# Rearranging TensorE and VectorE work in the scan loop of a fused decoder layer, and the variance of its second norm

## The chip, the cores and the metric

The kernel runs on the 8 cores of one Trainium2 chip, each on its own 128 tokens. A time is the device time of one execution, in microseconds (us): that of the slowest core, with what lies around its span. Lower is better.

## The reference, cut to what matters

One decoder layer with three parts, each followed by a layer norm: a Mamba block (a state recurrence over the sequence for 512 channels times 16 states), an attention that mixes channels by the softmax of a context's energies, and a feed-forward part whose weights are reduced to three values and whose activations are rounded to 8 bits.

```python
proj = einsum('blh,eh->bel', x, Win); hs, gate = proj[:, :DI], proj[:, DI:]
hs = silu(conv(hs, Wconv) + bconv)
dt = softplus(einsum('blr,dr->bld', dt_in, Wdt) + bdt)
dA, dBu = exp(A * dt), dt * Bm * hs
h = dA_t * h + dBu_t;  y_t = einsum('bdn,bn->bd', h, C_t)      # over l = 0..255
y = (y + hs * D) * silu(gate);  mamba = einsum('bdl,hd->blh', y, Wout)
x = layernorm(x + mamba)
x = layernorm(x + einsum('bln,bmn->blm', x, softmax(query @ key.T)))
wq = clip(round(w / mean(abs(w))), -1, 1) * mean(abs(w))       # both weights
x = layernorm(x + bitlinear(silu(bitlinear(x, W1)), W2))
```

## The kernel before, in words

Each core takes 128 tokens and the 128 ahead of them (`T` = 256 columns). The 512 channels are four chunks of 128 partitions, the 16 states of a chunk eight pairs, so the recurrence is 32 steps (`STEPS`), each a chunk and two states. A step goes through four engines:

- ScalarE makes the decays exp(A dt) (`decays`), two activations of 255 columns.
- TensorE makes the input terms B dt hs (`input_terms`) into one of four PSUM banks, two float32 products of 256 columns, each recorded as two passes. The last pair of each chunk (steps 7, 15, 23, 31) has its input terms from GpSimd (`ub`, by `input_terms` of GpSimd), from B broadcast over the partitions by a DMA (`Bb`).
- VectorE runs the recurrence as one scan over 512 columns (`scan_states`).
- GpSimd multiplies the last 128 tokens by C (`apply_c`, giving `hc`), and TensorE adds that transposed into y (`sum_y`), after the term with D (`skip_term`) at a chunk's first step.

All engines walk through the same slots s = 0 to 35. Steps are issued in slot s (TensorE, ScalarE, GpSimd) or s - 1 (VectorE), and `sum_y` of a step `LAG_Y` = 4 slots later. The tables `PE_AT`, `ACT_AT`, `POOL_AT` and `DVE_AT` say in which slot every other piece of work goes into which queue, and each engine takes its queue in that order, waiting on semaphores. Such pieces are: the gate's product (`gate`, its tanh on ScalarE and `gate_silu` on VectorE), the transposes of u = dt hs (`uT`), query and key (`qk`), the gate's last chunk transposed (`g2T`), the energies and their softmax, its transposed and normalized form (`attT`, read as `G`), that times Wout (`wg`), C times the gate for the last two steps (`Cg`), each chunk's gated y (`z`, `apply_gate`), its transpose (`zT`, read by ScalarE) and product with Wout (`add_z`, giving `vT`).

The weights of the feed-forward part are prepared in the same loop. The mean of |w1| is summed by VectorE in four pieces (`abs_w1`, three ahead of the loop, one in slot 1), that of |w2| by ScalarE in two (`abs_w2`); TensorE adds the pieces over the partitions (`sum_weights`, `wsum1`, `wsum2`), VectorE inverts (`weight_mean`), and ScalarE scales and takes the sign (`scale_weights`, `sign_weights`).

After the loop, TensorE gathers the second norm's input in two banks (`acc_vG` and `acc_v` from `vT`; `last_z_transpose` and `acc_last_z` for the last chunk, whose last step comes in through `late`), VectorE takes both banks' statistics (`second_norm`), GpSimd a root, and the quantized feed-forward part and the last norm follow. `BANK_USES` names in which order the eight PSUM banks are reused; `wait_free` waits for the reader of a bank's use before.

## Time and profile before

| | |
|---|---|
| median of the 3 runs (lowest to highest) | 80.21 us (80.21 to 80.48) |
| the profiled execution, its own time | 80.54 us |
| its span on the slowest core (core 2; the eight: 76.9 to 78.7) | 78.7 us |
| busy: TensorE, VectorE, ScalarE, GpSimd | 69.4, 60.5, 58.2, 44.4 us |
| scans, 32 on VectorE | 38.0 us |
| decays, 64 on ScalarE | 27.4 us |
| input terms, 112 passes on TensorE | 28.6 us |

Every trace time below is counted from the start of the span of core 2 in the profiled execution. A row of the time line gives start, length, engine, line, operation, the tiles written and read, the shapes, how many instructions are merged, and in brackets the engine's idle time ahead of it with what ended that. The length includes the last instruction's latency, so two rows of one engine may overlap. Busy shares are averages over stages with different limits; what one piece is worth is read from the waits of its own stage.

### The profile page before, as it was taken

The numbers are of one execution on the slowest core, as the hardware profiler recorded it, in microseconds if no ns is written. First come the engines' busy times: TensorE is split into PE (matmuls) and PEld (weight loads), VectorE is DVE, ScalarE is ACT, GpSimd is POOL, SyncE is SP. The second block draws the span as 40 slices with busy tenths as digits, with TensorE's granted clock in tenths as the row PEclk, the third lists the DMA queues.
The fourth block names the chain that finished last, engine by engine and source line by source line (L and its number), as shares of the span: only waits on it lengthen the run. The fifth ranks groups of instructions, "written<-read, shape, count | busy, mean of one in ns | idle before, by whom it ended". The sixth has DMA issues, their size and how long they took to land.

```text
span 78.7 us, 1225 instructions; the slowest of 8 cores (76.9 to 78.7 us)
## 1 busy us (share of the span) xinstructions
PE 69.4 (88%) x387; PEld 55.5 (71%) x388; DVE 60.5 (77%) x101; ACT 58.2 (74%) x118; POOL 44.4 (56%) x70
## 2 busy tenths in 40 slices
PE   4999889979999948999999999999999999698700
PEld 4995689858668826888898889987998864243400
DVE  1014881798999999889999999999996848559370
ACT  4258757399979999999999999994361499163730
POOL 3012993079966589958944679999995205010000
PEclk9999999999999999999999999999999999999995
DMA  0779999301588993000000000000000000000001
GB/s 9 233 195 225 240 317 327 143 5 53 59 350 218 374 363 128 0 4 0 0 4 0 8 0 0 0 0 0 0 0 0 0 8 0 0 0 0 0 0 67
DMA packets 3210, 6.56 MB, mean 83 GB/s; under 512 B 498, under 2 KB 1924, under 8 KB 2948
## 3 DMA queue, kind: packets, MB, share of 16 engines
q1 hardware_dynamic: 3060, 6.35, 25.9%
q10 hardware_dynamic: 144, 0.13, 0.5%
q8 instruction: 3, 0.05, 0.2%
q14 instruction: 3, 0.02, 0.1%
HBM read 6.34 MB, written 0.14 MB: 82 GB/s over the span
## 4 chain that ended last, share of the span: by engine, by line
PE 52%; DMA 23%; DVE 12%; SPq 4%; POOL 3%; issue 2%; ACT 2%; DVEq 0%; ACTq 0%
PE bank L467 22%; DMA Bb<-b_rows 13%; DMA wx<-in_wx 8%; PE bank L485 8%; SPq L284 3%; PE bank L356 3%; PE bank L366 2%; DMA c_rows<-bc_rows 2%; PE bank L539 2%; DVE hmax L1155 2%; POOL ub L918 2%; PE bank L549 1%; PE bank L586 1%; PE bank L426 1%; PE bank L436 1%
## 5 line engine op out<-in xcount | busy, mean ns | idle before, releaser
L1097 DVE TENSOR_TENSOR_SCAN h<-decay,bank 128x512 f32<-128x512 f32 x28 | 32.4, 1201 | 1.1 <-PE bank L467 1.0
L467 PE MATMUL bank<-diag_B,uT 128*128 128x256 f32 x112 | 28.6, 382 | 0.5 <-DVE uT L1063 0.5
L758 ACT ACTIVATE decay<-dt,negA 128x255 f32<-128x255 f32 x64 | 27.4, 506 | 0.0
L935 POOL TENSOR_TENSOR hc<-h,Cb 128x256 f32<-128x256 f32 x30 | 23.1, 793 | 6.0 <-DVE h L1097 3.7
L467 PEld LDWEIGHTS bank<-diag_B,uT 128*128 128x128 f32 x112 | 19.3, 190 | 2.4 <-DVE uT L1063 0.8
L485 PE MATMUL bank<-ident,hc 128*128 128x128 f32 x60 | 11.3, 276 | 1.5 <-POOL hc L935 1.4
L485 PEld LDWEIGHTS bank<-ident,hc 128*128 128x128 f32 x60 | 7.8, 141 | 4.6 <-POOL hc L935 2.7
L904 POOL TENSOR_TENSOR diag_B<-ident,bc 128x512 f32<-128x512 f32 x6 | 6.2, 1061 | 3.7 <-DVE diag_B L1047 3.7
L494 PE MATMUL bank<-w1q,identb 128*128 128x512 bf16 x26 | 5.9, 379 | 0.1
L918 POOL TENSOR_TENSOR ub<-u,Bb 128x512 f32<-128x512 f32 x4 | 5.1, 1278 | 1.2 <-DMA Bb<-b_rows 1.2
L1006 DVE SCALAR_TENSOR_TENSOR conv<-bank,vec,conv 128x255 f32<-128x255 f32 (+2 forms) x9 | 4.2, 480 | 2.0 <-ACT conv L665 1.7
L1097 DVE TENSOR_TENSOR_SCAN h<-decay,ub 128x512 f32<-128x512 f32 x4 | 5.6, 1396 | 0.0
L494 PEld LDWEIGHTS bank<-w1q,identb 128*128 128x128 bf16 x27 | 2.6, 98 | 3.1
L325 PE MATMUL bank<-ones 128*128 128x128 f32 x16 | 3.8, 431 | 1.2 <-DVE ones L998 1.2
L325 PEld LDWEIGHTS bank<-ones 128*128 128x128 f32 x16 | 3.5, 331 | 1.2 <-DVE ones L998 1.2
L338 PE MATMUL bank<-xT,win 128*128 128x256 f32 x16 | 4.3, 402 | 0.0
L338 PEld LDWEIGHTS bank<-xT,win 128*128 128x128 f32 x16 | 3.0, 204 | 1.1 <-DMA win<-in_win 0.8
L1000 DVE TENSOR_SCALAR negA<-negA 128x64 f32<-128x64 f32 x1 | 0.2, 197 | 3.9 <-ACT negA L804 3.9
L691 ACT ACTIVATE dt<-bank,vec 128x256 f32<-128x256 f32 x4 | 1.8, 475 | 1.8 <-PE bank L402 1.8
L356 PE MATMUL bank<-hs,wx 128*128 128x256 f32 x8 | 2.4, 403 | 0.6 <-DMA wx<-in_wx 0.6
L1155 DVE TENSOR_REDUCE hmax<-g 128x1 f32<-128x512 f32 x2 | 1.3, 680 | 1.8 <-ACT g L775 1.8
L764 ACT ACTIVATE zT<-bank 128x128 f32<-128x128 f32 x3 | 0.8, 280 | 2.4 <-PE bank L514 2.3
(150 smaller groups left out, 112.6 us busy)
## 6 DMA issues: line engine op xcount, KB each, us to landing
w1f<-in_w SPq DMA_DIRECT2D x1, 1024.0 KB, 8.7
w2f<-in_w SPq DMA_DIRECT2D x1, 1024.0 KB, 11.9
Cb<-c_rows SPq DMA_DIRECT2D x1, 768.0 KB, 7.9
wing<-in_wing SPq DMA_DIRECT2D x1, 512.0 KB, 9.6
win<-in_win SPq DMA_DIRECT2D x3, 128.0 KB, 4.1
woutT<-in_woutT SPq DMA_DIRECT2D x1, 384.0 KB, 10.8
xT<-in_xT SPq DMA_DIRECT2D x1, 256.0 KB, 3.6
wx<-in_wx SPq DMA_DIRECT2D x1, 256.0 KB, 6.5
```

What stands on the lines that cost most here:

```text
L325: nc.tensor.matmul(bank("bc")[:, 0:P], ones[:, 0:P], ones[:, 0:P], start=True, stop=True)
L338: mm = nc.tensor.matmul(bank(name)[:, 0:T], win[:, c, k, :], xT[:, k, :], start=(k == 0), stop=(k == HK - 1))
L356: mm = nc.tensor.matmul(bank("xdt")[:, 0:T], wx[:, ORDER[i], :], hs[:, ORDER[i], :], start=(i == 0), stop=(i == DC - 1))
L467: mm = nc.tensor.matmul(inputs(step).rearrange("p (j t) -> p j t", j=2)[:, :, half * M:(half + 1) * M], uT[:, c, half, :], diag_B[:, half, ...
L485: mm = nc.tensor.matmul(bank(f"y{c}")[:, 0:P], hc[:, step % HC_RING, j, :], ident[:, :], is_transpose=True, start=False, stop=(n + j == la ...
L494: nc.tensor.matmul(bank("q2T1"), identb[:, :], w1q[:, 0, 0:512], start=True, stop=True)
L758: a = nc.scalar.activation(decay[:, step % DECAY_RING, j, 1:T], dt[:, c, 1:T], ACT.Exp, scale=negA[:, i:i + 1])
L904: nc.gpsimd.tensor_tensor(diag_B[:, :, n, :], ident[:, :].unsqueeze(1).unsqueeze(1).to_broadcast([P, 2, 2, P]), bc[:, :, n].unsqueeze(3).t ...
L918: nc.gpsimd.tensor_tensor(ub[:, turn % 2, :, :], u[:, c, :].unsqueeze(1).to_broadcast([P, 2, T]), Bb[:, POOL_PAIRS.index(n // 2), :, :], A ...
L935: nc.gpsimd.tensor_tensor(hc[:, step % HC_RING, :, :], h[:, step % H_RING, :, M:T], factor, ALU.mult).then_inc(hc_ready, 1)
L1006: return nc.vector.scalar_tensor_tensor(out=conv[:, c, j:T], in0=bank(f"proj{c}")[:, 0:T - j], scalar=vec[:, V_CONV + c * K + K - 1 - j:V_ ...
L1097: nc.vector.tensor_tensor_scan(h[:, step % H_RING, :, :].rearrange("p j t -> p (j t)"), decay[:, step % DECAY_RING, :, :].rearrange("p j t ...
```

## The change

In TensorE's queue, the sums of y of steps 0 to 11 go one slot later (step 11 and 12 together in slot 16), with the D term of their chunk; the gate's product is cut in four, of which one goes ahead of slot 0 and three stay in slot 3; the sum of the w1 pieces moves from slot 4 to 6 and adds two pieces instead of four; Wout's product moves from slot 31 to 29; two places that add a transpose by a full product with the identity use the transpose form. In VectorE's queue, |w1| is one piece of three quarters ahead of the loop, the last quarter goes to ScalarE in slot 6, the mean moves from slot 5 to 7 and the first z from slot 12 to 14. In ScalarE's queue the scalings and signs of w1 and one of w2 come later. In GpSimd's, `Cg` goes from slot 22 to 17. `dt3` goes to another PSUM bank. In the second norm, eps (v0 + eps) + v1 becomes eps v0 + (v1 + eps^2), whose bracket needs the second aggregation alone.

```diff
-    ["bc", "y0", "y2", "acc0"],
-    ["dt0", "dt3", "gate", "g2T", "energy", "vT", "acc1"],
+    ["bc", "dt3", "y0", "y2", "acc0"],
+    ["dt0", "gate", "g2T", "energy", "vT", "acc1"],
...
-PE_AT = {"gate": 3, "uT": {3: 1, 8: 2}, "wsum1": 4, "g2T": 9, "qk": 9, "energy": 14, "wsum2": 15, "zT": {19: 0, 25: 1, 28: 2},
-         "add_z": {22: 0, 27: 1, 30: 2}, "attT": 23, "wg": 31, "vG": STEPS + 1, "v": STEPS + 2}
-ACT_AT = {"uT": {4: 1, 12: 2}, "gate": 5, "qk": 12, "ex": 18, "zT": {21: 0, 27: 1, 29: 2}, "g2T": 14, "attT": 25,
-          "w2_abs": {11: 0, 13: 1}, "scale": ({9: 0, 10: 1}, {22: 0}), "sign": {15: 0, 19: 1}}
-POOL_AT = {"ub": {4: 7, 12: 15, 20: 23, 25: 31}, "Cg": 22, "ssum": 19}
-DVE_AT = {"w1_abs": {1: 3}, "u": {4: 2, 5: 3}, "w1_mean": 5, "g2": 6, "z": {12: 0, 20: 1, 27: 2, 31: 3}, "energy": 15,
+Y_AT = {s: [s - LAG_Y] for s in SLOTS if s >= LAG_Y}
+Y_AT[LAG_Y] = []
+Y_AT.update({s: [s - LAG_Y - 1] for s in range(LAG_Y + 1, 16)})
+Y_AT[16] = [11, 12]
+
+PE_AT = {"gate": 3, "uT": {3: 1, 8: 2}, "wsum1": 6, "g2T": 9, "qk": 9, "energy": 14, "wsum2": 15, "zT": {19: 0, 25: 1, 28: 2},
+         "add_z": {22: 0, 27: 1, 30: 2}, "attT": 23, "wg": 29, "vG": STEPS + 1, "v": STEPS + 2}
+ACT_AT = {"uT": {4: 1, 12: 2}, "gate": 5, "w1_abs": 6, "qk": 12, "ex": 18, "zT": {21: 0, 27: 1, 29: 2}, "g2T": 14, "attT": 25,
+          "w2_abs": {11: 0, 13: 1}, "scale": ({14: 0, 15: 1}, {23: 0}), "sign": {17: 0, 20: 1}}
+POOL_AT = {"ub": {4: 7, 12: 15, 20: 23, 25: 31}, "Cg": 17, "ssum": 19}
+DVE_AT = {"u": {4: 2, 5: 3}, "g2": 6, "w1_mean": 7, "z": {14: 0, 20: 1, 27: 2, 31: 3}, "energy": 15,
           "w2_mean": 16, "ssum": 18, "vT": STEPS - 1}
...
-ABS_PIECES = (4, 2)
+W1_BY_VECTOR = 3 * HK * F // 4
...
+            def gate(quarter):
+
+                half, k = divmod(quarter, HK)
+                if quarter == 0:
+                    pe.wait_ge(ld["wing"], 16)
+                    wait_free(pe, "gate")
+                columns = slice(half * DI // 2, (half + 1) * DI // 2)
+                mm = nc.tensor.matmul(bank("gate")[:, columns], xT[:, k, M:T], wing[:, k, columns], start=(k == 0),
+                                      stop=(k == HK - 1), skip_group_check=True)
+                if quarter == 2 * HK - 1:
+                    mm.then_inc(full("gate"), 1)
...
-                            nc.tensor.matmul(bank("attT")[:, at:at + P], ident[:, :], ident[:, :], start=True, stop=False,
-                                             skip_group_check=True)
+                            nc.tensor.matmul(bank("attT")[:, at:at + P], ident[:, :], ident[:, :], is_transpose=True,
+                                             start=True, stop=False, skip_group_check=True)
...
-                    nc.tensor.matmul(bank("acc0")[:, k * P:(k + 1) * P], vT[:, k, :], ident[:, :], start=(k == 0), stop=False,
-                                     skip_group_check=True)
+                    nc.tensor.matmul(bank("acc0")[:, k * P:(k + 1) * P], vT[:, k, :], ident[:, :], is_transpose=True,
+                                     start=(k == 0), stop=False, skip_group_check=True)
...
+            gate(0)
             for s in SLOTS:
                 if s in PE_STEPS:
                     input_terms(s)
-                if s % PAIRS == LAG_Y % PAIRS and 0 <= s - LAG_Y < STEPS:
-                    skip_term(s // PAIRS)
-                if 0 <= s - LAG_Y < STEPS - LATE:
-                    sum_y(s - LAG_Y)
+                for step in Y_AT.get(s, []):
+                    if step % PAIRS == 0:
+                        skip_term(step // PAIRS)
+                    if step < STEPS - LATE:
+                        sum_y(step)
...
                 if s == PE_AT["gate"]:
-                    gate()
+                    for quarter in range(1, 2 * HK):
+                        gate(quarter)
...
+            def abs_w1():
+
+                act.wait_ge(ld["w1"], 16)
+                nc.scalar.activation(w1q[:, :, :].rearrange("p k f -> p (k f)")[:, W1_BY_VECTOR:], w1f[:, W1_BY_VECTOR:],
+                                     ACT.Abs, accum_out=wsum[:, 1:2]).then_inc(wabs_ready[0], 1)
...
-                nc.vector.tensor_reduce(wsum[:, i:i + 1], w1f[:, piece(w1f, i, ABS_PIECES[0])], AX.X, ALU.add,
+            def abs_w1():
+                dve.wait_ge(ld["w1"], 16)
+                nc.vector.tensor_reduce(wsum[:, 0:1], w1f[:, 0:W1_BY_VECTOR], AX.X, ALU.add,
                                         apply_absolute_value=True).then_inc(wabs_ready[0], 1)
...
-                nc.vector.bn_aggr(mv[:, 1, :], stats[:, 1, :])
-                link(nc.vector.bn_aggr(mv[:, 0, :], stats[:, 0, :]))
-                link(nc.vector.tensor_scalar(eps2[:, :], mv[:, 0, 1:2], EPS, EPS, ALU.add, ALU.mult))
-                nc.vector.tensor_tensor(vareps[:, 0:1], mv[:, 1, 1:2], eps2[:, :], ALU.add).then_inc(var_ready, 1)
+                nc.vector.bn_aggr(mv[:, 1, :], stats[:, 1, :]).then_inc(mean_ready, 1)
+                nc.vector.bn_aggr(mv[:, 0, :], stats[:, 0, :]).then_inc(mean_ready, 1)
+                dve.wait_ge(mean_ready, 1)
+                nc.vector.tensor_scalar(var1[:, :], mv[:, 1, 1:2], EPS * EPS, None, ALU.add).then_inc(mean_ready, 1)
+                dve.wait_ge(mean_ready, 3)
+                nc.vector.scalar_tensor_tensor(out=vareps[:, 0:1], in0=mv[:, 0, 1:2], scalar=EPS, in1=var1[:, :],
+                                               op0=ALU.mult, op1=ALU.add).then_inc(var_ready, 1)
```

How the queues stand at three places follows; a row is a line of the kernel, the operation, the tile written, the tiles read, the shape and how many in a row.

TensorE from slot 0 to slot 8, before (two products of `diag_B` and `uT` are one step's input; `wing,xT` is the gate, `ident,u` a transpose of u, `diag_D,hs` the D term, two of `ident,hc` one sum of y):

```order
L467 MATMUL bank<-diag_B,uT 128x2x128 x8
L346 MATMUL bank<-wing,xT 128x512 x2
L414 MATMUL bank<-ident,u 128x128 x2
L467 MATMUL bank<-diag_B,uT 128x2x128 x2
L477 MATMUL bank<-diag_D,hs 128x128
L485 MATMUL bank<-ident,hc 128x128 x2
L448 MATMUL bank<-wsum,mean_of 128x1 x4
L467 MATMUL bank<-diag_B,uT 128x2x128 x2
L485 MATMUL bank<-ident,hc 128x128 x2
L467 MATMUL bank<-diag_B,uT 128x2x128 x2
L485 MATMUL bank<-ident,hc 128x128 x4
L467 MATMUL bank<-diag_B,uT 128x2x128 x2
```

and in the change:

```order
L356 MATMUL bank<-wing,xT 128x256
L477 MATMUL bank<-diag_B,uT 128x2x128 x8
L356 MATMUL bank<-wing,xT 128x256 x3
L425 MATMUL bank<-ident,u 128x128 x2
L477 MATMUL bank<-diag_B,uT 128x2x128 x4
L487 MATMUL bank<-diag_D,hs 128x128
L495 MATMUL bank<-ident,hc 128x128 x2
L477 MATMUL bank<-diag_B,uT 128x2x128 x2
L495 MATMUL bank<-ident,hc 128x128 x2
L458 MATMUL bank<-wsum,mean_of 128x1 x2
L495 MATMUL bank<-ident,hc 128x128 x2
L477 MATMUL bank<-diag_B,uT 128x2x128 x2
```

A quarter of the gate's product went ahead of step 0's input, steps 4 and 5 have their inputs without a sum between, and the sums stand one slot later.

VectorE from the end of the preparation to scan 8, before (`h` is a scan):

```order
L1053 TENSOR_REDUCE wsum<-w1f 128x1 x3
L1097 SCALAR_TENSOR_TENSOR h<-decay,bank 128x512
L1053 TENSOR_REDUCE wsum<-w1f 128x1
L1097 SCALAR_TENSOR_TENSOR h<-decay,bank 128x512 x3
L1059 TENSOR_TENSOR u<-dt,hs 128x256
L1097 SCALAR_TENSOR_TENSOR h<-decay,bank 128x512
L1079 TENSOR_SCALAR wmean<-bank 128x1
L1081 RECIPROCAL winv<-wmean 128x1
L1059 TENSOR_TENSOR u<-dt,hs 128x256
L1097 SCALAR_TENSOR_TENSOR h<-decay,bank 128x512
L1030 SCALAR_TENSOR_TENSOR g<-gth,bank 128x512
L1097 SCALAR_TENSOR_TENSOR h<-decay,bank 128x512
```

and in the change:

```order
L1072 TENSOR_REDUCE wsum<-w1f 128x1
L1116 SCALAR_TENSOR_TENSOR h<-decay,bank 128x512 x4
L1078 TENSOR_TENSOR u<-dt,hs 128x256
L1116 SCALAR_TENSOR_TENSOR h<-decay,bank 128x512
L1078 TENSOR_TENSOR u<-dt,hs 128x256
L1116 SCALAR_TENSOR_TENSOR h<-decay,bank 128x512
L1050 SCALAR_TENSOR_TENSOR g<-gth,bank 128x512
L1116 SCALAR_TENSOR_TENSOR h<-decay,bank 128x512
L1098 TENSOR_SCALAR wmean<-bank 128x1
L1100 RECIPROCAL winv<-wmean 128x1
L1116 SCALAR_TENSOR_TENSOR h<-decay,ub 128x512
L1116 SCALAR_TENSOR_TENSOR h<-decay,bank 128x512 x6
```

The piece of |w1| between the first two scans is gone, and the mean and its inverse stand between scan 6 and scan 7, the one that reads `ub`.

TensorE from the input of step 29 to the product of `vT` with `G`, before (`G,wnat` is Wout's product, `zT,woutT` that of the third z):

```order
L467 MATMUL bank<-diag_B,uT 128x2x128 x2
L485 MATMUL bank<-ident,hc 128x128 x2
L539 MATMUL bank<-zT,woutT 128x128 x2
L485 MATMUL bank<-ident,hc 128x128 x2
L436 MATMUL bank<-G,wnat 128x256 x2
L485 MATMUL bank<-ident,hc 128x128 x4
L501 MATMUL bank<-G,vT 128x256 x2
```

and in the change:

```order
L495 MATMUL bank<-ident,hc 128x128 x2
L447 MATMUL bank<-G,wnat 128x256 x2
L477 MATMUL bank<-diag_B,uT 128x2x128 x2
L495 MATMUL bank<-ident,hc 128x128 x2
L549 MATMUL bank<-zT,woutT 128x128 x2
L495 MATMUL bank<-ident,hc 128x128 x6
L511 MATMUL bank<-G,vT 128x256 x2
```

Wout's product stands ahead of step 30's input instead of between the last sums of y.

## Rows read from the trace of the kernel before

**Rows 1.** Stretch 30 to 45 us: busy of PE, PEld, DVE, ACT, POOL; clock; DMA.

```profile
30.00:45.00 15.00, 15.00 (x88) 12.98 (x88) 14.26 (x17) 15.00 (x36) 11.12 (x14) 1.00 0.03 8
```

**Rows 2.** Chain that ended last, 27 to 32 us: start, length, what.

```profile
27.81 1.28 POOL ub L918
...
30.26 0.44 PE bank L414 x4
30.70 0.87 PE bank L467 x4
```

**Rows 3.** Cores: span and granted clock.

```profile
core 2: 78.7 us, clock 0.987
...
core 5: 78.0 us, clock 0.989
```

**Rows 4.** Time line of VectorE, 20 to 36 us.

```profile
20.22 0.66 DVE L1053 TENSOR_REDUCE wsum<-w1f 128x1 f32<-128x512 f32 x1
20.80 3.44 DVE L1097 TENSOR_TENSOR_SCAN h<-decay,bank 128x512 f32<-128x512 f32 x3
...
25.79 0.12 DVE L1079 TENSOR_SCALAR wmean<-bank 128x1 f32<-128x1 f32 x1
25.95 0.16 DVE L1081 RECIPROCAL winv<-wmean 128x1 f32<-128x1 f32 x1
...
29.63 1.22 DVE L1097 TENSOR_TENSOR_SCAN h<-decay,ub 128x512 f32<-128x512 f32 x1
...
33.74 2.33 DVE L1097 TENSOR_TENSOR_SCAN h<-decay,bank 128x512 f32<-128x512 f32 x2 [0.68 <-PE bank L467]
```

**Rows 5.** Time line of TensorE: the wait for `hc` 4, the product of slot 22.

```profile
29.83 0.44 PE L485 MATMUL bank<-ident,hc 128*128 128x128 f32 x2 [1.42 <-POOL hc L935]
...
47.77 0.61 PE L539 MATMUL bank<-zT,woutT 128*128 128x128 f32 x4
```

**Rows 6.** Tile view: count, then min, median and max in ns, first and last start.

```profile
L935 POOL TENSOR_TENSOR hc<-h,Cb x30: 721/731/1647, 23.0 to 58.7; 128x256 f32<-128x256 f32 x30
...
L1097 DVE TENSOR_TENSOR_SCAN h<-decay,ub x4: 1214/1305/1762, 29.6 to 60.8; 128x512 f32<-128x512 f32 x4
```

**Rows 7.** Time line of ScalarE, 22 to 46 us.

```profile
22.70 0.37 ACT L697 COPY uT<-bank 128x256 f32<-128x256 f32 x1 [0.51 <-PE bank L414]
...
24.25 3.29 ACT L758 ACTIVATE decay<-dt,negA 128x255 f32<-128x255 f32 x8
...
31.11 1.05 ACT L727 ACTIVATE w2q<-w2f 128x1024 bf16<-128x1024 f32 x1
...
45.48 0.28 ACT L764 ACTIVATE zT<-bank 128x128 f32<-128x128 f32 x1
```

**Rows 8.** Tile view of `w2f`: its load's issue, and its time to landing.

```profile
L284 SPq DMA_DIRECT2D w2f<-in_w x1: 680/680/680, 18.2 to 18.2; - x1
...
DMA to landing us min/median/max: 11.9/11.9/11.9
```

**Rows 9.** Time line of TensorE at the end of the loop.

```profile
57.32 1.03 PE L467 MATMUL bank<-diag_B,uT 128*128 128x256 f32 x4
...
60.37 1.03 PE L501 MATMUL bank<-G,vT 128*128 128x256 f32 x4
...
61.68 0.27 PE L529 MATMUL bank<-ident,z 128*128 128x128 f32 x1
```

**Rows 10.** Time line of VectorE from scan 30 to the second norm.

```profile
58.44 1.20 DVE L1097 TENSOR_TENSOR_SCAN h<-decay,bank 128x512 f32<-128x512 f32 x1
59.55 0.40 DVE L1114 TENSOR_TENSOR vT<-xT,bank 128x256 f32<-128x256 f32 x1
60.57 0.29 DVE L1108 SCALAR_TENSOR_TENSOR z<-bank,g 128x128 f32<-128x128 f32 x1 [0.63 <-PE bank L485]
...
63.97 0.43 DVE L1130 BATCH_NORM_STATS2 stats<-bank 128x6 f32<-128x256 f32 x1 [1.19 <-PE bank L553]
...
65.15 0.15 DVE L1135 TENSOR_SCALAR eps<-mv 128x1 f32<-128x1 f32 x1
```

More of the change, by code:

```diff
@@ L175, in decoder_layer @@
         zT = sb("zT", [P, DC, M])
-        wsum = sb("wsum", [P, sum(ABS_PIECES)])
+        wsum = sb("wsum", [P, 2 * PIECES])
         wmean = sb("wmean", [P, 2])
@@ L182, in decoder_layer @@
         mv = sb("mv", [P, 2, 2])
-        eps2 = sb("eps2", [P, 1])
+        var1 = sb("var1", [P, 1])
         vareps = sb("vareps", [P, 2])
@@ L236, in decoder_layer @@
         hv_ready, hq_ready = sem("hv_ready"), sem("hq_ready")
+        mean_ready = sem("mean_ready")
         var_ready, std_ready, rstd_ready = sem("var_ready"), sem("std_ready"), sem("rstd_ready")
@@ L269, in wait_dt, with piece @@
             wait_read(eng, f"dt{c}")
-        def piece(tile, i, pieces=PIECES):
-            size = tile.shape[1] // pieces
+        def piece(tile, i):
+            size = tile.shape[1] // PIECES
             return slice(i * size, (i + 1) * size)
@@ L340, in proj @@
                 mm.then_inc(full(name), 1)
-            def gate():
-                pe.wait_ge(ld["wing"], 16)
-                wait_free(pe, "gate")
-                for k in range(HK):
-                    mm = nc.tensor.matmul(bank("gate"), xT[:, k, M:T], wing[:, k, :], start=(k == 0),
-                                          stop=(k == HK - 1))
-                mm.then_inc(full("gate"), 1)
+            def gate(quarter):
[8 more added lines that the diff above has]
+                    mm.then_inc(full("gate"), 1)
             def dt_input(i):
@@ L439, in sum_weights @@
             def sum_weights(i):
-                name, lo = f"wsum{i + 1}", i * ABS_PIECES[0]
-                hi = lo + ABS_PIECES[i]
-                pe.wait_ge(wabs_ready[i], ABS_PIECES[i])
+                name, lo, hi = f"wsum{i + 1}", i * PIECES, (i + 1) * PIECES
+                pe.wait_ge(wabs_ready[i], PIECES)
                 wait_free(pe, name)
@@ L724, in abs_w2 @@
                     act.wait_ge(ld["w2"], 16)
-                at = ABS_PIECES[0] + i
-                part = piece(w2f, i, ABS_PIECES[1])
-                nc.scalar.activation(w2q[:, :, :].rearrange("p k h -> p (k h)")[:, part], w2f[:, part],
+                at = PIECES + i
+                nc.scalar.activation(w2q[:, :, :].rearrange("p k h -> p (k h)")[:, piece(w2f, i)], w2f[:, piece(w2f, i)],
                                      ACT.Abs, accum_out=wsum[:, at:at + 1]).then_inc(wabs_ready[1], 1)
@@ L826, in _ @@
                     gate_tanh()
+                if s == ACT_AT["w1_abs"]:
+                    abs_w1()
                 if s == ACT_AT["attT"]:
@@ L1048, in first_B_diagonals @@
                 a.then_inc(diag_low_ready, 1)
-            def abs_w1(i):
-                if i == 0:
-                    dve.wait_ge(ld["w1"], 16)
-                nc.vector.tensor_reduce(wsum[:, i:i + 1], w1f[:, piece(w1f, i, ABS_PIECES[0])], AX.X, ALU.add,
+            def abs_w1():
+                dve.wait_ge(ld["w1"], 16)
+                nc.vector.tensor_reduce(wsum[:, 0:1], w1f[:, 0:W1_BY_VECTOR], AX.X, ALU.add,
                                         apply_absolute_value=True).then_inc(wabs_ready[0], 1)
@@ L1204, in _ @@
             read_uT0()
-            for i in range(ABS_PIECES[0] - 1):
-                abs_w1(i)
+            abs_w1()
             for s in SLOTS:
@@ L1223, in _ @@
                     dt_times_hs(DVE_AT["u"][s])
-                if s in DVE_AT["w1_abs"]:
-                    abs_w1(DVE_AT["w1_abs"][s])
                 if s == DVE_AT["vT"]:
```

## The prediction

> **What bounds the kernel now.** I read the table of stretches first. Between 30 and 45 us ScalarE is busy 15.00 of 15 us, TensorE 15.00 and VectorE 14.26 [rows 1]: three engines are nearly full, so work taken off one is worth only what the others let through. Next the chain of waits. It reaches GpSimd's first multiplication `ub`, which had waited for the broadcast of B and ran 1.28 us from 27.81 [rows 2]; from there it runs through TensorE's queue to the second norm. What the chain calls TensorE's time must still be held against the waits of the others, so I then read each queue by itself.
>
> VectorE's loop: 32 scans, one each 1.13 us when nothing stands between them (three in 3.44, the last end included). Between scan 0 and scan 1 stands a fourth piece of the sum of |w1|, from 20.22 to 20.80. Scan 10 began at 33.74 after 0.68 us of waiting for TensorE, the only long gap [rows 4]. TensorE's part of that gap: at 29.83 it had stood 1.42 us for the product `hc` of step 4, with the input of step 10 queued behind [rows 5]. GpSimd could not give it sooner, because `ub` ran first. Then ScalarE: from 31.11 to the end of `zT` 0 at 45.64 its rows have no gap [rows 7]. Last, the end of the loop: VectorE waited 0.63 us for the last y sums before the third gate product, and these sums stand in TensorE's queue behind the product with Wout, four passes of 256 columns, 0.87 us as an input's [rows 2, 10].
>
> The slowest core is core 2 with 78.7 us; core 5 has 78.0 [rows 3]. The profiled execution took 80.54 us, so 1.84 us lie around its span; the median of the runs shown is 80.21, 0.33 less.
>
> **The change, part by part (core 2).**
>
> *First half of the loop.* The sum of |w1| leaves slot 1: 0.58 us off VectorE (20.80 less 20.22). The three pieces before the loop become one of the same length, which ends as before, ahead of scan 0. Scan 7 reads `ub`, ready at 27.81 + 1.28 = 29.09 [rows 2], and was begun at 29.63 [rows 4], so at most 0.54 can be had here. But the mean of |w1| and its inverse (25.79 to 26.11, [rows 4]) now stand between scan 6 and scan 7. GpSimd's `hc` 4 can start in that time, and the two rows of [rows 6] show that a scan of `ub` and an `hc` do not run side by side: `hc` takes 731 ns in the median and 1647 at most, a scan of `ub` 1214 at least and 1762 at most. So scan 7 may begin at 29.1 (gain 0.54) or after `hc` 4, at 29.8 (loss 0.15). I take 29.75, since the multiplication is issued the moment `ub` ends. On a core whose `ub` is early the loss is one `hc` less the 0.32 of the mean, some 0.4, and of the 0.58 about 0.15 stays.
>
> *The wait of 0.68.* The sums of y go one slot later, so TensorE puts four transposes and the input of step 9 (0.44 and 0.87, [rows 2]) ahead of its wait for `hc` 4. The wait does not vanish (TensorE has nothing else), but after it only the sum itself (two transposes, 0.22), the query/key product (0.87, as wide as an input), one transpose (0.11, a quarter of the 0.44 of four) and the input of step 10 (0.87) are left [rows 2]: 29.8 + 2.07 = 31.9. Scan 10 wants its input at 29.75 + 3 x 1.13 = 33.15. The wait goes, and scan 10 begins 0.6 earlier than at 33.74 (1.2 at best). Cores without this wait have the 0.15 alone.
>
> *ScalarE.* It gets a quarter of |w1| (half of a 1024-wide row's 1.05 at 31.11, and a read-out; I take 0.58, bounds 0.5 and 1.05) ahead of its work on w2. Its two scalings of w1 (1024 wide, so 1.04 each, as the row at 31.11) move from slots 9 and 10 to 14 and 15. The read of `uT` 1 had waited 0.51 us to 22.70 and now comes 0.43 sooner, since a quarter of the gate product moves into TensorE's half microsecond before step 0. From there: 22.27 + 1.55 (the read, the decays of step 5 and the tanh: 22.70 to 24.25) + 0.80 (the decays of step 6; [rows 7] have four steps in 3.29, the last end included) + 0.58 + five steps of 0.80 = 29.2. But w2 lands at 18.2 + 11.9 = 30.1 [rows 8], so ScalarE waits 0.9. Before, it took 14.53 us from there to the end of `zT` 0 (31.11 to 45.64); now two scalings more, 2.08: 30.1 + 16.6 = 46.7, **1.1 later than before**, while the rest is earlier.
>
> *TensorE's second half.* Slot 22 needs this `zT` 0. Before, TensorE began that product at 47.77 [rows 5] and ended the input of step 30 at 58.35 [rows 9], 10.58 later. Now it stands ready and waits until 46.75; between lie two products with the identity in one pass for two (0.22 less, twice the 0.11) and the product with Wout, moved ahead of step 30 (0.87 more): 46.75 + 11.2 = 57.95. VectorE alone would reach scan 30 at 58.44 - 0.6 = 57.85. Both agree: scan 30 at 57.95, **0.5 earlier**. On cores whose w2 lands earlier VectorE decides, with 0.15.
>
> *End of the loop.* Before, 5.53 us lie between scan 30 (58.44) and the norm's first statistics (63.97) [rows 10]. Now Wout's product is out of the way, the last sums end before the read of `vT`, and the 0.63 goes. The path becomes: `vT` 1.11 + 0.40 + 0.05 after scan 30, then 1.31 from TensorE's product with it to the last z transpose (60.37 to 61.68, [rows 9]), then 2.29 to the statistics, less 0.10 for a shorter `acc_v` (its 0.22 is mostly covered by ScalarE's copy of the last z): 5.06. **0.48 less.** Nothing at all is the lower bound, 0.8 the upper.
>
> *Variance.* One dependent step, 0.15 at 65.15 [rows 10], with the wait behind it at most 0.2; the step for the second variance now hides behind the first aggregation's end and a wait is still paid. I take 0.10.
>
> Costed at nothing: half of the products of the first weight sum and the bank of `dt3` (TensorE is ahead of VectorE there, and has 1.42 us to wait at 29.83; without that cover some tenths either way), the later first z (its transpose is wanted seven slots on), and `Cg` in slot 17 (GpSimd then gives `hc` 18 late, but TensorE waits for `zT` 0 in that slot anyway).
>
> Sum for core 2: 0.5 + 0.48 + 0.10 = 1.1, so 77.6. For cores like 5: 0.15 + 0.48 + 0.10 = 0.7, so 77.3. The slowest stays core 2 or one like it: 80.54 - 1.1 = 79.45 against the profiled execution. Against the median I take a little less than the mean of 1.1 and 0.7, as the slowest core of those runs may be of either kind: 80.21 - 0.8 = **79.4 us**.
>
> **The rivals.**
>
> *TensorE is the bound the chain shows.* Then each piece off its queue counts: of its wait, the 1.31 now filled with four transposes and an input; 0.22 at the attention; 0.1 at `acc_v`; 0.1 for the variance: 1.7, so 78.5. For it: no gap in its rows after 29.83. Against it: VectorE waited for it only 0.68 there, and ScalarE's rows are as dense.
>
> *Port.* Each scan of `ub` comes behind a GpSimd operation in full. Scans 15 and 23 have the form that took 1214 to 1762 ns; scan 7 at 0.73 rather than 0.4, and up to 0.55 more on another, take 0.8 of the gain: about 80.2. For it: GpSimd's queue is reordered around just these scans. Against it: scans 15 and 23 have paid some already.
> By the Trainium skill's page "SBUF — State Buffer", section "SBUF: two separate sides", VectorE and GpSimd share a port pair that one of them holds for a whole instruction, when VectorE reads two SBUF operands as here; the 1647 ns of an `hc` agrees. Taken to the letter, the rule would have scan 7 begin no earlier than before on every core, and the sum would be 0.55 (the end and the variance with nothing from the loop), so 79.65.
>
> *ScalarE becomes the end (the slower side).* Its work before `zT` 0 grows by 0.58 and it now waits for w2. Place: TensorE's product in slot 22. Price: each microsecond by which `zT` 0 comes later is one of the time. It decides once `zT` 0 is later than 46.75, and eats the whole 1.1 when `zT` 0 ends at 47.85, which is w2 landing 13.0 us after its issue instead of 11.9, or as much more work. With 14.0 the time is 2.1 above the forecast, some 81.3. Against it: nothing in the change moves that load.
> By the Trainium skill's page "Perfetto Trace Analysis", section "Identifying the Most-Contended Engine", occupancy names the bound for ScalarE, but a busy TensorE does not tell how near it is to its limit. By that, ScalarE's 15.00 of 15 would make the added 0.58 a loss in full, the loop would be longer by it and the end shorter by 0.58: 80.2, no change. But the decays of step 9 are done at 27.5 [rows 7], two microseconds before scan 7, so a busy ScalarE does not yet hold VectorE, and I do not follow the rule all the way.
>
> **How the numbers follow.** A change of under 0.5% (0.4 us) is about what a measurement of this kernel cannot tell from none. Chances: the forecast 0.64, giving 79.4 with 0.4 either side (its bounds at scan 7, at the end and at the variance); TensorE's bound 0.15; port 0.14; ScalarE 0.07. Faster by over 0.5% means below 79.8: nearly nine tenths of the forecast and all of the first rival, 0.72. Within: the rest of the forecast and most of the port, 0.20. Slower: 0.08. The range leaves out the ScalarE case and the best of the first rival: 78.7 to 80.1.
>
> **What would show it.** Right: scan 0 and 1 follow each other; no gap of VectorE at scan 10; ScalarE waits for w2 before |w2|; TensorE waits in slot 22; no wait before the third z; 5.0 to 5.1 us from scan 30 to the statistics. Wrong: scan 7 beginning before 29.2 with `hc` 4 behind it (a larger gain); TensorE's input later than the scans by more than 0.1 us (Wout's product in slot 29 too early); `zT` 0 after 47.8; a granted clock at half in the loop, which now stands at 1.00 [rows 1].

## The result and the profile after

The change takes 81.08 us in the median of 20 runs, the kernel before, run beside it on the same chip, 80.59. The ratio is 1.0053, with a 95% interval of 1.0031 to 1.0074: slower by half a per cent, where 79.4 us and a gain of one per cent were forecast. Here and below the ratios leave out executions in a slower state (three of the change's 20) and the medians do not, so a ratio is not the quotient of the two medians. The profiled execution took 80.89 us, with a span of 79.1 us on its slowest core, again core 2; the eight spans are 77.9 to 79.1.

Scan 0 begins between 18.04 and 20.31 us, differently from core to core and from one execution to the next; core 2's began at 19.08 before and at 20.10 now. I therefore count each core from its own scan 0, read off VectorE's time line, and take the mean of the eight cores ("the statistics" are the second norm's first statistics):

| from scan 0, us | to scan 8 | to scan 24 | to the read of `vT` | from there to the statistics | in all |
|---|---|---|---|---|---|
| before | 11.72 | 31.78 | 39.80 | 4.42 | 44.22 |
| the change | 11.14 | 30.90 | 40.29 | 4.21 | 44.50 |

So three quarters of the loop are won as intended, 0.58 us up to scan 8 and 0.88 up to scan 24, and the last quarter loses 1.37. That quarter is VectorE's time line of core 2, from scan 27 on; the bracket is the idle time ahead of a row, and what ended it:

```profile
54.59 2.33 DVE L1116 TENSOR_TENSOR_SCAN h<-decay,bank 128x512 f32<-128x512 f32 x2
57.10 1.22 DVE L1116 TENSOR_TENSOR_SCAN h<-decay,bank 128x512 f32<-128x512 f32 x1 [0.19 <-PE bank L477]
59.05 1.22 DVE L1116 TENSOR_TENSOR_SCAN h<-decay,bank 128x512 f32<-128x512 f32 x1 [0.73 <-PE bank L477]
60.19 0.40 DVE L1133 TENSOR_TENSOR vT<-xT,bank 128x256 f32<-128x256 f32 x1
60.50 0.28 DVE L1127 SCALAR_TENSOR_TENSOR z<-bank,g 128x128 f32<-128x128 f32 x1
...
64.40 0.43 DVE L1149 BATCH_NORM_STATS2 stats<-bank 128x6 f32<-128x256 f32 x1 [1.46 <-PE bank L563]
```

Against [rows 10], two waits are new: 0.19 us before scan 29 and 0.73 before scan 30. Both numbers stand, to within 0.01, on every one of the eight cores. The 0.63 before the last gated y (z 3, which the forecast calls the third z) is gone. TensorE's time line of the same core shows what lies behind the 0.73:

```profile
56.04 1.03 PE L477 MATMUL bank<-diag_B,uT 128*128 128x256 f32 x4
56.90 0.38 PE L495 MATMUL bank<-ident,hc 128*128 128x128 f32 x2
57.12 1.03 PE L447 MATMUL bank<-G,wnat 128*128 128x256 f32 x4
57.99 1.03 PE L477 MATMUL bank<-diag_B,uT 128*128 128x256 f32 x4
...
60.73 1.10 PE L511 MATMUL bank<-G,vT 128*128 128x256 f32 x4 [0.40 <-DVE vT L1133]
...
62.11 0.27 PE L539 MATMUL bank<-ident,z 128*128 128x128 f32 x1
62.22 0.38 PE L518 MATMUL bank<-ident,vT 128*128 128x128 f32 x2
62.83 1.10 PE L559 MATMUL bank<-wout,zT 128*128 128x256 f32 x4 [0.23 <-ACT zT L808]
```

Wout's product begins at 57.12 and the input of step 30 only at 57.99, 0.87 later; it ends at 59.02, and scan 30 begins at 59.05. Behind it TensorE itself waits: 0.40 us for `vT` and 0.23 for ScalarE's copy of the last z. The time that it gave away ahead of step 30 comes back as idle time.

The first half shows the other steps. VectorE's rows of core 2 around scan 7, and its row that spans scan 10:

```profile
29.26 0.13 DVE L1098 TENSOR_SCALAR wmean<-bank 128x1 f32<-128x1 f32 x1
29.42 0.16 DVE L1100 RECIPROCAL winv<-wmean 128x1 f32<-128x1 f32 x1
29.62 1.56 DVE L1116 TENSOR_TENSOR_SCAN h<-decay,ub 128x512 f32<-128x512 f32 x1
31.11 6.75 DVE L1116 TENSOR_TENSOR_SCAN h<-decay,bank 128x512 f32<-128x512 f32 x6
```

Scans 8 to 13 follow each other without a gap, so the 0.68 of [rows 4] is gone. Scan 7 is 1.56 us long where it was 1.22. ScalarE, by its time line, reached w2 at 30.29, just as it landed (issued at 19.2, 11.1 us to landing) and so with no wait recorded, and the transposed first z at 46.76; TensorE did not wait for it in slot 22 (its row there, 47.18, has no bracket):

```profile
30.29 1.06 ACT L745 ACTIVATE w2q<-w2f 128x1024 bf16<-128x1024 f32 x1
...
46.76 0.27 ACT L782 ACTIVATE zT<-bank 128x128 f32<-128x128 f32 x1
```

On four other cores ScalarE did wait for w2, 0.18 to 0.48 us. TensorE waited for ScalarE on all eight, though not in slot 22 but ahead of the energies, for `g2T` (0.20 to 0.95, where four cores of the kernel before wait 0.46 to 0.72). The first row is ScalarE of core 4, the second TensorE of core 5:

```profile
29.77 1.06 ACT L745 ACTIVATE w2q<-w2f 128x1024 bf16<-128x1024 f32 x1 [0.41 <-DMA w2f<-in_w]
...
36.63 1.10 PE L403 MATMUL bank<-qk 128*128 128x256 f32 x4 [0.95 <-ACT g2T L804]
```

### The profile page after: what moved, and what is told of

Same layout as the page of the kernel before. It is cut to its first block, busy times and chain, and to the rows that moved or that the text cites. A ratio compares the mean times of both kernels' runs of the same rounds, so it can differ in the third digit from the quotient of the medians.

```text
span 79.1 us, 1216 instructions; the slowest of 8 cores (77.9 to 79.1 us)
## 1 busy us (share of the span) xinstructions
PE 68.9 (87%) x384; PEld 55.4 (70%) x384; DVE 59.8 (76%) x98; ACT 58.5 (74%) x120; POOL 44.5 (56%) x70
## 4 chain that ended last, share of the span: by engine, by line
PE 43%; ACT 20%; DVE 13%; DMA 7%; POOL 7%; issue 5%; SPq 2%; DVEq 0%; ACTq 0%; POOLq 0%
PE bank L477 15%; ACT decay L776 10%; DMA win<-in_win 7%; POOL hc L955 5%; PE bank L495 3%; PE bank L367 3%; ACT w2q L745 3%; PE bank L345 3%; PE bank L413 2%; SPq L291 2%; PE bank L377 2%; PE bank L356 2%; DVE hmax L1177 2%; DVE h L1116 2%; PE bank L559 1%
## 5 line engine op out<-in xcount | busy, mean ns | idle before, releaser
L495 PE MATMUL bank<-ident,hc 128*128 128x128 f32 x60 | 11.1, 275 | 0.8 <-POOL hc L955 0.8
L678 ACT ACTIVATE conv<-bank,vec 128x256 f32<-128x256 f32 x3 | 1.7, 565 | 2.1 <-PE bank L345 2.0
L687 ACT ACTIVATE hs<-conv 128x256 f32<-128x256 f32 x4 | 1.5, 409 | 1.4 <-DVE conv L1026 1.4
## 6 DMA issues: line engine op xcount, KB each, us to landing
w2f<-in_w SPq DMA_DIRECT2D x1, 1024.0 KB, 11.1
```

Of the source, the lines that this page charges most:

```text
L495: mm = nc.tensor.matmul(bank(f"y{c}")[:, 0:P], hc[:, step % HC_RING, j, :], ident[:, :], is_transpose=True, start=False, stop=(n + j == la ...
```

## The experiments

Ratios are against the kernel before, run on the same chip, with 95% intervals (experiments 5 to 8 on another chip than the rest); the times from scan 0 are means of the eight cores of the profiled execution, as in the table above. Where I say "the product alone" I mean the first experiment.

**1. Wout's product back in slot 31.**

```diff
-"attT": 23, "wg": 29,
+"attT": 23, "wg": 31,
```

> The change with Wout's product back in slot 31. Theory W (Wout's product ahead of step 30's input is what lost the time): VectorE's gaps of 0.19 and 0.73 us ahead of the last two scans on TensorE inputs go (under 0.1 and 0.2), the wait before the third z comes back (about 0.6), from scan 0 to the second norm's statistics 43.6 to 44.0 us as the mean of the cores (change 44.5, before 44.2), ratio to before 0.993 to 0.999. Theory S (ScalarE's later scalings and signs hold TensorE from slot 14 on): the two gaps shrink by half at most, since TensorE is late anyway; ratio 1.000 to 1.005.

Measured: 80.31 us, ratio 0.9961 (0.9923 to 1.0). Up to `vT` 39.43, from there 4.42, in all 43.85 against the change's 44.50. VectorE of core 5:

```profile
55.45 2.33 DVE L1116 TENSOR_TENSOR_SCAN h<-decay,bank 128x512 f32<-128x512 f32 x2 [0.19 <-PE bank L477]
57.70 0.40 DVE L1133 TENSOR_TENSOR vT<-xT,bank 128x256 f32<-128x256 f32 x1
58.72 0.29 DVE L1127 SCALAR_TENSOR_TENSOR z<-bank,g 128x128 f32<-128x128 f32 x1 [0.63 <-PE bank L495]
```

Scans 29 and 30 stand in one row again, so the 0.73 is gone on all eight cores, and the 0.63 before the z is back. The 0.19 before scan 29, which was to go too, stays on all eight: Wout's product does not make it (experiments 7 and 11 remove it on four cores and on all). The slot of one product decides the sign of the whole change: 0.86 us up to `vT`, of which 0.21 is given back behind it. What is left of the gain is small: the ratio's interval reaches 1.0.

**2. The kernel before with that one move and nothing else.**

```diff
-"attT": 23, "wg": 31,
+"attT": 23, "wg": 29,
```

> The kernel before with Wout's product alone moved from slot 31 to 29. Theory W: VectorE waits 0.7 to 0.9 us ahead of scan 30, the 0.63 before the third z goes, scan 0 to statistics 44.6 to 44.9 us, ratio to before 1.004 to 1.009. Theory S: without ScalarE's new order TensorE has a lead that covers the 0.87, so scan 30 waits under 0.3, the end is shorter, ratio 0.996 to 1.000.

Measured: 81.26 us, ratio 1.0067 (1.0027 to 1.0107); up to `vT` 40.57 (0.77 more than before), from there 4.22. VectorE of core 5, a core that had no wait in its loop before:

```profile
59.36 1.22 DVE L1097 TENSOR_TENSOR_SCAN h<-decay,bank 128x512 f32<-128x512 f32 x1 [0.73 <-PE bank L467]
60.50 0.39 DVE L1114 TENSOR_TENSOR vT<-xT,bank 128x256 f32<-128x256 f32 x1
60.81 0.28 DVE L1108 SCALAR_TENSOR_TENSOR z<-bank,g 128x128 f32<-128x128 f32 x1
```

The same 0.73 appears on all eight cores without any other part of the change, as theory W had it. TensorE had next to no slack there to begin with.

**3. The change with ScalarE's scalings and signs in their old slots**, and **4. the |w1| part alone** (the three quarters on VectorE, the last on ScalarE, the later sum and mean; the gate's product in quarters, but all in slot 3, and `dt3` in its new bank; all else as before).

```diff
-"scale": ({14: 0, 15: 1}, {23: 0}), "sign": {17: 0, 20: 1}}
+"scale": ({9: 0, 10: 1}, {22: 0}), "sign": {15: 0, 19: 1}}
```

```diff
-ABS_PIECES = (4, 2)
+W1_BY_VECTOR = 3 * HK * F // 4
...
-"wsum1": 4, 
+"wsum1": 6, 
...
-"gate": 5, "qk": 12,
+"gate": 5, "w1_abs": 6, "qk": 12,
...
-"w1_abs": {1: 3}, "u": {4: 2, 5: 3}, "w1_mean": 5, "g2": 6,
+"u": {4: 2, 5: 3}, "g2": 6, "w1_mean": 7,
```

> The change with ScalarE's scalings and signs back in the slots of before (9, 10, 22 and 15, 19). Theory W: TensorE's wait for the gate's transposed chunk goes, the gap ahead of scan 30 stays at 0.5 to 0.8, ratio to before 1.002 to 1.006. Theory S: the waits of TensorE for ScalarE at the energies and at slot 25 go, the gap ahead of scan 30 falls under 0.3, scan 0 to statistics 43.7 to 44.1, ratio 0.993 to 0.999.

> Of the change the parts on the sum of |w1| alone (three quarters on VectorE ahead of the loop, one on ScalarE in slot 6, its sum in slot 6, the mean in slot 7; gate in halves and dt3's bank as in the change, gate in slot 3). From scan 0 to scan 7 0.2 to 0.7 us less than before's 10.6 (0.58 off VectorE, less what scan 7 loses to GpSimd's multiplication that the mean lets ahead). Theory W: nothing takes this back in the loop's second half but TensorE's own pace, so scan 30 gains 0.1 to 0.5, ratio 0.994 to 0.999. Theory S: ScalarE's added 0.58 us comes back as late transposes of z, ratio 0.999 to 1.003.

Measured: 82.93 us, ratio 1.0303 (1.024 to 1.0365), and 81.7 us, ratio 1.0129 (1.0066 to 1.0192). In all, from scan 0 to the statistics, 46.21 and 45.02. By these both are slower than the change (44.50), the second with a ratio whose interval overlaps the change's, and neither theory had forecast either time. ScalarE's row of core 2 in the first of them, and TensorE's two long waits of core 2 in the second:

```profile
28.93 1.15 ACT L754 ACTIVATE w1f<-w1f,winv 128x1024 f32<-128x1024 f32 x1 [0.78 <-DVE winv L1100]
```

```profile
34.70 0.49 PE L484 MATMUL bank<-diag_D,hs 128*128 128x128 f32 x2 [1.43 <-ACT uT L706]
...
38.32 1.10 PE L400 MATMUL bank<-qk 128*128 128x256 f32 x4 [0.75 <-ACT g2T L800]
```

With the mean in slot 7, a scaling in slot 9 waits for it, and the read of `uT` and of `g2T` stand behind it in ScalarE's queue; in experiment 3 TensorE then stands 1.82 to 1.84 us ahead of the energies on every core. So ScalarE's later scalings are not a cost of their own; the later mean needs them. Experiment 3 says one thing more: with ScalarE's old order the waits of 0.19 and 0.73 at scans 29 and 30 stand unchanged on all eight cores, so theory S, by which the second was to fall under 0.3, fails.

**5. TensorE's part alone on the kernel before**: y sums one slot later, the gate in quarters, `dt3` in its new bank.

```diff
+Y_AT.update({s: [s - LAG_Y - 1] for s in range(LAG_Y + 1, 16)})
+Y_AT[16] = [11, 12]
...
+            gate(0)
             for s in SLOTS:
```

> The kernel before with the TensorE part alone: y sums one slot later, the gate's product in quarters, dt3's bank. Theory T (TensorE's queue, with the waits of its second half, sets the end; what is won before step 23 is lost again): scan 10's 0.68 us wait goes where it was there (core 2), the scans up to 23 are up to 0.6 earlier on such cores, and from scan 0 to the second norm's first statistics the mean of the eight cores stays at 44.2 within 0.15; time ratio 0.998 to 1.002. Rival P (the prediction's step): the gain at scan 10 is kept to the end, so a core with the wait is 0.6 shorter, the others equal; ratio 0.992 to 0.997.

Measured: 80.37 us, ratio 0.9954 (0.9921 to 0.9988). VectorE has no gap from scan 0 to `vT` on any core; up to `vT` 39.68, 43.62 to 44.38 in all, mean 44.10. The ratio lies in rival P's range; the mean of 44.10 would suit theory T as well, but it falls short of 44.22 by about what core 2 alone had lost (its 44.89 before, the other seven 43.84 to 44.38). With no gap of VectorE at scans 29 and 30, TensorE does not take the gain back. By the ratios this part alone is worth as much as the whole change without its move of Wout's product.

**6. `g2T` read one slot earlier on ScalarE; 7. `Cg` in slot 15; 8. both**, each with Wout's product in slot 31.

```diff
-"g2T": 14, "attT": 25,
+"g2T": 13, "attT": 25,
...
-"Cg": 17,
+"Cg": 15,
```

> The change with Wout's product back in slot 31, and ScalarE's read of g2T one slot earlier, ahead of the first scaling of w1. Theory S (ScalarE's late scaling holds TensorE at the energies, 0.83 to 0.88 us on cores 0 and 5, and that time is never won back): scan 0 to statistics 0.3 to 0.8 shorter than the 43.85 with the product in slot 31 alone, ratio to before 0.987 to 0.993. Theory G (GpSimd's product of slot 21, behind the earlier Cg, holds TensorE in slot 25, so TensorE only waits there instead): the 0.88 at the energies goes, the 0.25 in slot 25 grows to 0.5 or more, and scan 0 to statistics stays within 0.15 of 43.85; ratio 0.994 to 0.998.

> The change with Wout's product back in slot 31, and Cg in slot 15, where GpSimd has 1.16, 0.77 and 0.38 us of waits, instead of slot 17. Theory G: the wait of 0.25 in slot 25 goes on all cores, the input of step 30 is 0.25 earlier, the 0.19 at scan 29 goes: scan 0 to statistics 0.2 to 0.3 under 43.85. Theory S: the wait in slot 25 is small against what was lost at the energies; under 0.1 shorter.

> Both: g2T read in slot 13 and Cg in slot 15, Wout's product in slot 31. Theories G and S together (TensorE is full from the energies to the statistics and the two waits are in a row): no wait of TensorE at the energies, under 0.1 in slot 25, no gap of VectorE before scan 29, and scan 0 to statistics 0.4 to 0.7 under 43.85; ratio to before 0.987 to 0.993. Rival V (VectorE's scans decide as soon as TensorE waits no more in slot 25): 0.2 to 0.3 under 43.85, as with Cg alone; ratio 0.992 to 0.996.

Measured: ratios 0.9972 (0.994 to 1.0004), 0.9971 (0.9934 to 1.0009) and 0.9988 (0.9957 to 1.0018); in all 43.76, 43.94 and 43.98. None differs from the 43.85 by more than cores differ among themselves. But each wait is replaced by the next one. TensorE of core 3 with the earlier read, where the energies no longer wait:

```profile
46.77 0.68 PE L549 MATMUL bank<-zT,woutT 128*128 128x128 f32 x4 [0.53 <-ACT zT L782]
...
51.48 0.30 PE L524 MATMUL bank<-ident,z 128*128 128x128 f32 x1 [0.32 <-ACT G L722]
```

With the earlier `Cg`, four cores have no wait before scan 29, but scan 23, which reads `ub`, is 1.75 to 1.77 long on every core instead of 1.20 to 1.40 on seven of the eight; the shortest time from scan 0 to `vT` is 39.18 or 39.19 in each of experiments 1 and 6 to 8. The total of experiment 6 is what theory G said, but experiment 7, its own test, gained nothing, and experiment 8 met neither of its two forecasts. Theories S and G each miss as a single cause: ScalarE, GpSimd and TensorE are within some tenths of each other here.

**9. The mean of |w1| behind scan 7; 10. two of ScalarE's pieces later**, both with Wout's product in slot 31, the second with the earlier read of `g2T`.

```diff
-"w1_mean": 7,
+"w1_mean": 8,
```

```diff
-"scale": ({14: 0, 15: 1}, {23: 0}), "sign": {17: 0, 20: 1}}
+"scale": ({14: 0, 15: 1}, {28: 0}), "sign": {17: 0, 33: 1}}
```

> The change with Wout's product in slot 31, and the mean of |w1| behind scan 7 instead of ahead of it. Theory L (VectorE is the bound of the loop, and scan 7 is longer only because the mean lets GpSimd's product start first): scan 7 takes 1.12 to 1.2 us instead of 1.60 on the cores whose ub is early, and scan 0 to the second norm's statistics is 0.3 to 0.45 shorter than the 43.85 with the product alone; ratio to before 0.990 to 0.994. Rival T (TensorE, held by GpSimd in slot 25, gives scans 29 and 30 their input no sooner): scan 7 shortens, but the wait of 0.19 at scan 29 grows to 0.5 or more and scan 0 to statistics stays within 0.1 of 43.85.

> The change with Wout's product in slot 31, the read of g2T in slot 13, and two of ScalarE's pieces later: the second sign of w1 from slot 20 to 33, the first scaling of w2 from 23 to 28. Theory A (with the energies' wait gone ScalarE holds TensorE in slots 22 and 25, 0.53 to 0.91 and 0.32 to 0.53 us on the cores read): both waits go, and scan 0 to statistics is 0.2 to 0.5 under the 43.76 with the earlier read alone; ratio to before 0.988 to 0.994. Rival L (VectorE with its scans behind GpSimd's products decides): both waits go, and scan 0 to statistics stays at 43.6 to 43.8.

Measured: ratios 0.993 (0.9893 to 0.9968) and 0.9929 (0.9896 to 0.9962); in all 43.81 and 43.79. In the first, scan 7 is 1.19 on three cores, but 1.51 to 1.73 on five, and up to `vT` none is under 39.19: the total is rival T's, though the wait at scan 29 stayed at 0.19 and did not grow to 0.5. In the second the waits in slots 22 and 25 for ScalarE are gone (a new one of 0.26 stands ahead of the attention's transposes), one core comes to 43.15, and one spends 2.55 in a single scan (below). So one by one neither lowers the mean time from scan 0; the ratios, which take in the start, lie 0.3% under that of the product alone, within their intervals.

**11. All of these together, with a new order at the end; 12. the new order at the end by itself** (both with the product out of slot 29: it stands behind the last sums of y, writes another bank, and the last z is transposed ahead of the product of `vT` with `G`).

```diff
-    ["bc", "dt3", "y0", "y2", "acc0"],
+    ["bc", "dt3", "y0", "y2", "wg", "acc0"],
...
                 if s == PE_AT["vG"]:
+                    wout_G()
+                    last_z_transpose()
                     acc_vG()
                 if s == PE_AT["v"]:
-                    last_z_transpose()
                     acc_v()
```

> All together: g2T read in 13, the sign in 33 and the scaling of w2 in 28, Cg in 15, the mean behind scan 7, and at the end Wout's product behind the last sums of y (in another bank) with the last z transposed ahead of the product of vT with G. If theory L holds: scans without a gap up to vT, scan 0 to vT 38.6 to 38.9 (floor until now 39.18), vT to statistics 4.1 to 4.2, scan 0 to statistics 42.8 to 43.1; ratio to before 0.982 to 0.987. If T or A holds and another wait takes over: scan 0 to vT not under 39.1, and only the end's 0.2 to 0.3 is had, ratio 0.990 to 0.994.

> The change with Wout's product behind the last sums of y, in a bank of its own turn, and the last z transposed ahead of the product of vT with G. The theory that TensorE decides the end: VectorE's 0.63 us ahead of the third z goes, TensorE's 0.23 for ScalarE's copy goes, TensorE's work is the same, so vT to statistics falls from 4.42 to 4.1 to 4.25, without the 0.73 at scan 30; scan 0 to statistics 43.5 to 43.7. Rival (GpSimd's product of step 30 comes later than Wout's product ends, and the transposed z waits for it): vT to statistics 4.35 to 4.5.

Measured for the order alone: 80.33 us, ratio 0.9914 (0.9879 to 0.995); up to `vT` 39.39, from there 4.18, in all 43.57, as expected. Measured for all together: 80.05 us against 80.79, ratio 0.9884 (0.9838 to 0.9931); up to `vT` 39.25 (38.85 to 39.66), from there 4.18, in all 43.43. This version is the fastest of those run, 1.2% under the kernel before; its interval overlaps that of the new order alone. VectorE of its core 1:

```profile
53.98 4.54 DVE L1115 TENSOR_TENSOR_SCAN h<-decay,bank 128x512 f32<-128x512 f32 x4
58.44 0.39 DVE L1132 TENSOR_TENSOR vT<-xT,bank 128x256 f32<-128x256 f32 x1
58.75 0.28 DVE L1126 SCALAR_TENSOR_TENSOR z<-bank,g 128x128 f32<-128x128 f32 x1
...
62.62 0.43 DVE L1148 BATCH_NORM_STATS2 stats<-bank 128x6 f32<-128x256 f32 x1 [1.43 <-PE bank L563]
```

and TensorE of the same core:

```profile
58.54 1.03 PE L447 MATMUL bank<-G,wnat 128*128 128x256 f32 x4
59.41 0.69 PE L536 MATMUL bank<-hc,ident 128*128 128x128 f32 x4
59.93 0.27 PE L539 MATMUL bank<-ident,z 128*128 128x128 f32 x1
60.04 1.03 PE L511 MATMUL bank<-G,vT 128*128 128x256 f32 x4
60.91 0.38 PE L518 MATMUL bank<-ident,vT 128*128 128x128 f32 x2
61.12 1.03 PE L559 MATMUL bank<-wout,zT 128*128 128x256 f32 x4
```

No gap before scans 29 and 30, none before the z, and no wait of TensorE from Wout's product to the last sum: the two waits that the change left in TensorE, 0.40 and 0.23, are filled. The loop fell short of what was expected (39.25 in the mean where 38.6 to 38.9 was named, and the ratio lies between the two ranges named): VectorE has no gap on seven of the cores, and its scans of `ub` are what is left, 1.19 to 1.73 for scan 7 and 1.75 to 1.78 for scan 23. The end fell as expected.

## Why the prediction was wrong

**The step that failed** is the one from TensorE to the other cores: "On cores whose w2 lands earlier VectorE decides, with 0.15." TensorE decides scan 30 on all eight, and on the seven cores other than core 2 it came 0.58 later (38.60 before, 39.18 now, from scan 0) instead of 0.15 earlier. The forecast put 0.87 us of Wout's product ahead of step 30's input on a core where TensorE was to be held up by `zT` 0, and took for granted that on the other cores VectorE would be late enough to hide it. [Rows 9, 10] already said otherwise: the input of step 30 ended at 57.32 + 1.03 = 58.35, and scan 30 began at 58.44, 0.09 later. In the kernel before this is so on every core. With no more than 0.09 to hide in, 0.87 must cost nearly 0.8, and experiment 2 measured 0.77. Even the 0.09 is not all slack: where scan 30 did wait, it began 0.04 after its input's end, and 0.04 is also the distance at scan 29 in the kernel before, on all eight cores. TensorE was level with VectorE there already, though no wait shows. The prediction named this very sign ("Wout's product in slot 29 too early") without pricing it.

By its other steps:

- *Scan 0 and 1 follow each other, the wait of 0.68 goes*: right. Experiment 5 shows the second by itself, kept to the end. Its size was too small: counted from scan 0, core 2 began scan 10 at 14.66 before (33.74 less 19.08) and now at 13.23 (scan 8 at 31.11 less 20.10, and two scans of 1.11 in the row of six), 1.43 earlier where 0.6 was taken and 1.2 named as the best.
- *Scan 7*: sized too low as well. The forecast left 0.15 of the 0.58 on cores whose `ub` is early and took a loss of 0.12 on core 2. Counted from scan 0, scan 7 begins 0.77 earlier in the mean (10.60 before, 9.83 now) and is 0.21 longer (1.19 to 1.40), with 1.56 to 1.73 on three cores, so scan 8 begins 0.58 earlier in the mean and 0.68 on core 2. The price of GpSimd's product was there, at half of the 0.4 that was taken. By the Trainium skill's page "SBUF — State Buffer", section "SBUF: two separate sides", the port pair goes to whichever of the two engines starts first; the rows below agree (1.61 us for a scan that began 0.20 behind a product). What the prediction read from it, that scan 7 could begin no earlier on any core, does not follow: it begins earlier on all eight.
- *ScalarE*: the 16.6 us from w2 to the end of `zT` 0 came out at 16.63 on core 2 (30.29 to 46.92, the next row's start, which is how the forecast read its 45.64 too). The 0.9 of waiting for w2 did not: core 2's scan 0 came 1.02 later than before and w2's landing only 0.2. So, counted from scan 0, `zT` 0 was done at 45.90 where 46.7 was forecast, and TensorE's product of slot 22 came at 46.16, unhindered. The path from there to the end of step 30's input was 11.84 instead of 11.2 (58.00 less 46.16), with the wait of 0.23 for `hc` 21 in slot 25 in it. So TensorE's 57.95 came out, at 58.00, from two misses that cancel, which is luck, and core 2 gained 0.41 at scan 30 instead of 0.5 (scan 0 to scan 30: 39.36 before, 38.95 now).
- *The end of the loop*, 5.06 us from scan 30 to the statistics: measured 64.40 - 59.05 = 5.35, so 0.18 instead of 0.48. The product with `vT` began 0.54 after `vT` and not 0.45; it took 1.38 and not 1.31 to the last z; and the 0.10 for the one-pass `acc_v` was not had, as TensorE waits 0.23 for ScalarE behind it.
- *Variance*: 0.06 for 0.10. From the first statistics to the start of the last norm's output the cores took 12.22 before and 12.16 now.

In the mean of the cores: up to `vT` without Wout's product 0.37 gained (39.80 to 39.43), the product 0.86 lost (39.43 to 40.29), 0.21 gained at the end, 0.06 at the variance: 0.22 slower, where the timing says 0.43 (0.25 to 0.6). The rest is the start and which core is slowest, and was not followed. In these traces scan 0 begins at 18.79 in the mean before and at 19.28 with the change, but at 19.23 in experiment 2, which alters nothing ahead of the loop; so they do not show that the change moved it.

None of the rivals was the case. The slower one priced ScalarE's `zT` 0, which held TensorE in slot 22 on no core; it shares with what happened only the form, a piece placed ahead of what the scans wait for, and TensorE itself carried that piece.

**Where the loop's gain went without that move.** Of 0.82 us won up to scan 24 (31.78 to 30.96 in experiment 1) 0.37 is left at `vT`. But 0.33 of the 0.82 is scan 23 itself, which reads `ub` and takes 1.75 in the mean before and 1.42 in experiment 1; up to its start only 0.49 is won (30.10 to 29.61). The shorter scan 23 is not seen at `vT`: from its start to the read of `vT` the mean is 9.70 before, 9.81 in experiment 1 and 9.66 in the last version, where the scan takes 1.76. In all the traces here every core without the 0.19 at scan 29 has a scan 23 of 1.74 or more; why the two go together was not followed. In that stretch TensorE has no wait in experiment 1 but for GpSimd's `hc` 21 or ScalarE's `G`.

With all the moves made at once (experiment 11) TensorE is ahead again: the input of step 30 ends 0.39 to 0.81 before its scan, on all eight cores, where it was 0.09 in the kernel before and in experiments 1 and 12, and no core waits at scan 29. At `vT` this is 39.25 against 39.39 for the new order at the end alone, less than cores differ among themselves. Of the 0.42 us that the last version gains over experiment 1, 0.28 comes with the end's new order by itself; that the other moves shorten the mean time is not shown. Which of them could be left out was not tried.

## What to carry to other kernels

Before an operation is put ahead of another engine's input, look how long that input stood ready in the profile: where it ended 0.09 us before it was wanted, each tenth in front of it is one of the time, on every core. Idle time late in a queue is no place that an earlier slot can use: fill it where it stands, by changing the order around the wait (0.24 us here, against 0.65 lost by moving the same product two slots up). When three engines are within tenths of each other, taking one wait away moves the time to the next: none of experiments 6 to 10 changed the mean from scan 0 to the statistics by more than 0.13 us.
